# A join's output products wait for the attention outputs of their own batch

## The edit

The wait at the head of `pe_join` for all tiles of the attention is taken out. `outputs(t)` waits instead, at the first tile of each batch (`t` 0 and 4), for half of the tiles (those of batch 0) or all of them. All three joins use the function.

```diff
     def pe_join(pe, jn, a, then=None):
-        pe.wait_ge(a.out_done, a.tiles)
-
         def outputs(t):
             b, c = t // 4, (t % 4) * 128
+            if t % 4 == 0:
+                pe.wait_ge(a.out_done, (b + 1) * a.tiles // B)
             if t >= 2:
                 pe.wait_ge(jn.added, jn.base + t - 1)
```

## The computation

```python
# layer 0: 8 heads of 40; a small second attention is added ahead of Wout
hs = _mha(query, keyt, valt)
out = (hs + ca_hs2) @ Wout + b_out + residual
# layer 1: 20 heads of 16
h1 = _ln(x, n1_g, n1_b)
x = _attn(h1, h1, q1, k1, v1, o1_w, o1_b, heads) + x      # self attention
h2 = _ln(x, n2_g, n2_b)
x = _attn(h2, context, q2, k2, v2, o2_w, o2_b, heads) + x # cross attention
h3 = _ln(x, n3_g, n3_b)
a, g = jnp.split(h3 @ ff_w1 + ff_b1, 2, axis=-1)
out = (a * gelu(g)) @ ff_w2 + ff_b2 + x
```

## The kernel as it stood

| what | value |
|---|---|
| time, median of 3 (range) | 932.01 us (931.64 to 942.07) |
| the profiled execution's own time | 929.86 us |
| its span | 928.1 us |
| mean granted TensorE clock | 0.935 of full speed |
| TensorE matmul busy | 846.6 us (91%) |
| VectorE busy | 615.7 us (66%) |
| ScalarE busy | 471.1 us (51%) |
| GpSimd busy | 82.1 us (9%) |
| chain that ended last | TensorE 60%, VectorE 25%, DMA 7%, ScalarE 4% |

### Its profile

How to read it: one execution, slowest core, us unless ns; L and a number is a source line. 1 busy time by engine, 2 the same in 40 slices (tenths; PEclk the granted TensorE clock), 3 DMA queues, 4 the chain that set the end, 5 groups by cost and what they waited for, 6 DMA issues and landing times.

```text
span 928.1 us, 11355 instructions
## 1 busy us (share of the span) xinstructions
PE 846.6 (91%) x4148; PEld 463.3 (50%) x4148; DVE 615.7 (66%) x1156; ACT 471.1 (51%) x682; POOL 82.1 (9%) x109
## 2 busy tenths in 40 slices
PE   4659989999999999999988789999999998799998
PEld 3646744444466566333334543333333332478988
DVE  4245547777683655799965587999999981756132
ACT  4523444445552442466775404776777778455030
POOL 3200000400004021000000300000000000130000
PEclk9978999999998997699999755999999999989999
DMA  5938668533301065222125230222222000600000
GB/s 217 276 104 235 198 174 270 184 97 85 101 19 65 3 205 163 61 73 68 45 49 90 77 105 1 53 53 53 53 53 52 1 2 2 240 1 1 29 1 29
DMA packets 30966, 83.18 MB, mean 90 GB/s; under 512 B 5172, under 2 KB 9212, under 8 KB 28606
## 3 DMA queue, kind: packets, MB, share of 16 engines
q1 hardware_dynamic: 30110, 79.71, 30.3%
q0 software_dynamic: 800, 2.73, 1.0%
HBM read 56.12 MB, written 25.89 MB: 88 GB/s over the span
## 4 chain that ended last, share of the span: by engine, by line
PE 60%; DVE 25%; DMA 7%; ACT 4%; issue 3%; POOL 1%; SPq 1%; DVEq 0%; ACTq 0%; POOLq 0%
PE PS L859 16%; PE PS L802 13%; DVE maxp L961 10%; PE PS L1390 8%; PE PS L553 7%; PE PS L839 6%; DVE negm L961 5%; PE PS L1402 4%; DMA k_d<-split 2%; PE PS L1200 2%; DMA ca_nat<-in_ca 2%; DVE turned L994 1%; DMA q_sl<-msplit 1%; ACT probs L925 1%; DMA w_v<-in_Wv 1%
## 5 line engine op out<-in xcount | busy, mean ns | idle before, releaser
L925 ACT ACTIVATE probs<-PS 128x1024 f32<-128x1024 f32 (+1 forms) x336 | 311.8, 972 | 149.5 <-PE PS L839 144.1
L961 DVE TENSOR_REDUCE maxp<-PS 128x1 f32<-128x512 f32 x448 | 280.0, 678 | 46.9 <-PE PS L802 45.7
L802 PE MATMUL PS<-k_sl,q_sl 48*128 48x512 f32 (+3 forms) x640 | 262.1, 489 | 24.3 <-DMA q_sl<-q_d 11.9
L802 PEld LDWEIGHTS PS<-k_sl,q_sl 48*128 48x128 f32 (+2 forms) x640 | 119.2, 199 | 200.9 <-DVE maxp L961 120.7
L839 PE MATMUL PS<-q_sl,k_sl 50*128 50x512 f32 (+3 forms) x672 | 202.2, 431 | 8.6 <-ACT probs L925 5.2
L961 DVE TENSOR_REDUCE negm<-PS 128x1 f32<-128x512 f32 (+1 forms) x192 | 120.9, 678 | 27.7 <-PE PS L802 27.6
L839 PEld LDWEIGHTS PS<-q_sl,k_sl 50*128 50x128 f32 (+2 forms) x672 | 102.1, 190 | 56.1 <-ACT probs L925 24.6
L859 PE MATMUL PS<-probs,v2c 128*32 128x512 f32 x640 | 87.4, 616 | 1.0
L591 DVE TENSOR_TENSOR split<-PS,split 128x512 fp32r<-128x512 f32 (+3 forms) x54 | 34.7, 649 | 50.1 <-ACT split L568 50.0
L859 PE MATMUL PS<-probs,v0c 128*64 128x512 f32 (+1 forms) x256 | 62.9, 613 | 0.0
L568 ACT CAST split<-PS 128x512 fp32r<-128x512 f32 (+3 forms) x54 | 29.9, 554 | 57.5 <-PE PS L553 45.3
(11 more groups left out here) (180 smaller groups left out, 989.1 us busy)
## 6 DMA issues: line engine op xcount, KB each, us to landing
k_d<-split SPq DMA_DIRECT2D x20, 512.0 KB, 3.6
q_d<-split SPq DMA_DIRECT2D x12, 512.0 KB, 3.2
k_sl<-k_d SPq DMA_DIRECT2D x8, 640.0 KB
k_sl<-k_d SPq DMA_DIRECT2D x40, 128.0 KB
q_sl<-q_d SPq DMA_DIRECT2D x40, 128.0 KB
k_sl<-k_d SPq DMA_DIRECT2D x20, 256.0 KB
w_raw<-in_ff_w SPq DMA_DIRECT2D x1, 3840.0 KB, 11.7
k_d<-split SPq DMA_DIRECT2D x10, 256.0 KB, 3.7
```

The source lines that it names most:

```text
L802: nc.tensor.matmul(PS[0:a.qt, SBANKS[k % 3], 0:cn], q_view(g)[f:f + a.rows, j // a.stack, q * a.qt:(q + 1) * a.qt], k_view(g)[f:f + a.rows ...
L925: nc.scalar.activation(probs[0:a.size[t], x % PRING, :, 0:a.nq], PS[0:a.size[t], 2 * (x % 2):2 * (x % 2) + 2, 0:a.nq], ACT.Exp, scale=a.sc ...
L961: nc.vector.tensor_reduce((maxp if nch > 1 else negm)[0:a.qt, g.turn, o:o + 1], PS[0:a.qt, SBANKS[k % 3], 0:a.chunks[c][1]], AX.X, ALU.max ...
```

## Expected

It took a serial chain at the starts of joins 1 and 2 (last transpose, tile 0's product, first add) to bound the kernel's end: 1.0 + 2.06 = 3.1 us, 932.0 - 3.1 = 928.9 us, between 925.5 and 933.0.

## On the chip

Run time went down by 1.0%.

| what | before | after |
|---|---|---|
| median of 6 timings (range) | 935.24 us (931.64 to 942.07) | 926.86 us (924.28 to 928.74) |
| ratio, 95% interval | | 0.990 (0.985 to 0.995) |
| the profiled execution, its span | 929.86 us, 928.1 us | 928.74 us, 926.9 us |
| TensorE busy, granted clock | 846.6 us, 0.935 | 851.4 us, 0.936 |

The kernel is faster by about 1%, less than the 2% that the chances speak of. The two profiled executions differ by 1.2 us of span alone, so the first question is what in them belongs to the change.

A forecast was written before the change was run, and what follows sets the result against it.

The forecast's parts named there:

- the chances: Whole kernel: faster by over 2% 0.01, within 2% 0.97, slower by over 2% 0.02.
- The place: Starts of joins 1 and 2 gain from tile 0's earlier product; join 0, where TensorE waits for the small attention, gives nothing.
- The sizes: Before VectorE's first add: about 1.0 us less of 1.07 us idle in join 1, 2.06 us less in join 2.
- The passing on: Both gains sit on the chain and should pass through to the kernel's end: 1.0 + 2.06 = 3.1 us.
- No harm: No work added; tile 4's wait for batch 1 met long before; feed-forward weights, loaded no sooner, land before they are needed.
- The slow side: After join 1, TensorE held at the low clock some 25 us more: about 9 us longer, kernel about 938 us.

## Afterwards

### Why the prediction was right, and where it was mis-sized

The main cause of the gain is the chain from the last turning of attention outputs to a join's first add. TensorE no longer waits out the turning before it runs tile 0's product, so VectorE finds the product done. In the traces this went from 4.57 to 3.43 us in join 1 and from 4.57 to 2.39 us in join 2: 3.3 us in all. That is somewhat more than half of the 5.8 us by which the means of all later executions differ; the rest goes with a higher granted clock, whose cause is open.

- **The place.** The claim was that joins 1 and 2 gain and join 0 does not. Held: with the change in join 2 alone the kernel took 0.996 of the time before (0.993 to 0.999). With it in join 1 alone it took 0.998 (0.996 to 1.001), which by itself can't be told from nothing; the trace has its 1.14 us. Join 0 was not tried alone. In the traces before and after, its own products follow the work ahead of them with no idle time of TensorE, so the old wait held nothing up there, and its first add was released by TensorE's small product of the other attention (line 1210).
- **The sizes.** 1.0 us in join 1, where a weight split of 1.1 us on VectorE already hid part of the product, and 2.06 us in join 2. Measured were 1.14 and 2.18. The 0.1 us more in each is that the add starts 0.07 to 0.08 us before the recorded end of VectorE's instruction ahead of it, where the forecast let it start just after.
- **The passing on.** The claim was that both gains reach the end in full. With tile 0's product run four times the two chains grew by 9.7 us and the kernel went from 933.03 to 939.88 us, 1.009 times (1.006 to 1.012); one join's share alone would be 1.005. At equal granted clock the changed kernel is 3.0 ± 0.8 us faster.
- **No harm.** Loads and later waits took nothing back: from join 2's first add to the feed-forward's first product it is 23.2 us before and after. The slow side, in which the clock would stay low for longer after join 1 and the kernel take about 938 us, didn't come: no execution of the changed kernel took more than 932.16 us.
- **The total was too small.** The forecast was 928.9 us, 3.1 us less than the 932.0 that it started from; measured were 932.87 us on average before (47 executions beside the later runs) and 927.03 after (25 executions), 5.8 us. What the sum lacks is a term for the granted clock of TensorE, which was taken as a risk on the slow side alone, with no term on the fast side. Its mean was 0.938 after against 0.933 before, and executions differ by 5.9 us for 0.01 of it, so 0.0048 ± 0.0022 goes with 2.8 ± 1.3 us. That is a split of the measured difference and doesn't show that the change raises the clock. The forecast is within 2 us of the measured mean although it has no such term: the term is small, and 932.0 happened to lie 0.9 us under the later mean of 932.87, which is luck. The first timings gave 8.4 us between medians because the kernel before happened to come out 2 us higher than later.

Why the changed kernel has the higher clock is open. The difference of 0.0048 ± 0.0022 came in each of its three sets of executions, against both sets of the kernel before, so chance is unlikely. The runs speak against the filled idle time as the cause: with it filled by products that are thrown away and the wait kept, the kernel took 932.93 us beside 933.03, and its clock was 0.0006 ± 0.0035 above that of the kernel before. Neither join alone has it clearly (0.935 and 0.933), and the kernel made slower by product repeats has it too (0.938, of 6 executions only). So a shift of what follows against the clock's changes is a guess that fits and wasn't tested. One small effect was seen: in the trace with the change in join 1 alone, join 2's old idle time of 2.7 us was followed by a granted clock of 0.61, and the product took 2.80 us for 1.87. The changed kernel has no such idle time; but of six such idle times, in the four traces that have any, this was the only one that a low clock followed.

The largest part of the spread between the traces lies elsewhere, in how long the clock stays low at the start of the cross attention, which differed by some 20 us between executions of the same work (41 to 65 us from 500 to 600 us, in the eight traces): with the change in join 2 alone the profiled execution took 294.9 us from join 1's first add to the last turning ahead of join 2, the one of before 288.9.

The Trainium skill, "TensorE: Matmul & The Clock Gate", Part 1: The HAM clock gate, says that a monitor of TensorE's recent activity passes its clock at 1.2 or 2.4 GHz, and that one kernel differs from run to run in where the change falls. The traces agree: whole stretches stand at 0.50 and at 1.00, and the same work reached the last turning ahead of join 1 between 491.0 and 498.4 us in the eight traces.

### What to carry to other kernels

A wait for all of a buffer ahead of a loop that reads it in parts costs the first part's work at the start of the loop, even where the loop has slack later. What it is worth is read from the idle time of the engine that waits for that part, less what that engine has to do anyway: 2.1 us where it had nothing, 1.1 where it had a split. And a gain of 3 us in 930 can't be judged from a few timings of a kernel whose executions range over 15 us: set times beside the granted clock of each, and measure the same chain in the traces.

### What the runs showed of the hardware

TensorE's products of one kind cost less in a row than alone: six instructions of 128x320 took 1.87 us from the first start to the last end, and each further six that followed directly, in a row of 24, added 1.6 us. The granted clock stayed at 0.50 to 0.57 for 40 us while TensorE was recorded as busy for 38.5 of them, in one execution, and was at 1.00 for the second half of the same windows in another. And 2.7 us without TensorE work were followed by a granted clock of 0.61 once, and by 1.00 the five other times.
